# Adding the experts' first bias on VectorE behind the turn, with GELU behind it, and moving two shifts from GpSimd to VectorE

## The edit

The first bias is no longer a matmul. `hidden` starts its own accumulation; ScalarE copies the hidden values out without GELU (`h_copy`); they are turned; VectorE adds the bias, laid out with hidden features on the partitions (`b1T`), as it takes the turned values out of PSUM (`h_turn`); ScalarE then applies GELU in place (`gelus`), and `expert_out` waits for that. In ScalarE's list of a step `gelus(s)` stands behind `c_turn(s - 2)` and ahead of `h_copy(s + 1)`. The biases come in by two transfers instead of one. The shifts of rows 6 and 7 of the second sequence go from GpSimd to VectorE, and each of VectorE's shifts 4 to 7 now stands ahead of `xsT_tiles(0, j)`.

```diff
-        bhl = sb("bhl", [P, HID + D], F32R)
+        b2hl = sb("b2hl", [P, D], F32R)
+        b1T = sb("b1T", [P, NG, HC, GE])
...
-        ON_POOL = [(0, 2), (0, 3), (0, 6), (0, 7), (1, 6), (1, 7)]
+        ON_POOL = [(0, 2), (0, 3), (0, 6), (0, 7)]
...
-            sp.dma_start(bdup[:], a["p_bias"]).then_inc(m["in_phi"], 16)
+            sp.dma_start(bdup[:], a["p_b2"]).then_inc(m["in_phi"], 16)
+            sp.dma_start(b1T[:], a["p_b1"]).then_inc(m["in_b1"], 16)
...
                 xs_factors(0, j)
-            for x in ON_POOL[4:]:
-                shift(*x)
...
-            def hidden_bias(g):
+            def hidden(g):
+                r = g % RING
                 if g >= 1:
-                    pe.wait_ge(m["hid_gelu"], g)
+                    pe.wait_ge(m["hid_copied"], g)
                 else:
                     pe.wait_ge(m["xs_norm"], PAIRS + 1)
-                pe.wait_ge(m["pick_ready"], g + 1)
-                mm(bank(0)[:, 0:HID], pick[:, g % PB, :], bhl[:, 0:HID], start=True, stop=False, skip_group_check=True)
-
-            def hidden(g):
-                r = g % RING
...
-                                  w1r[r][:, 3 * (j // 2) + j % 2 + half, :], start=False, stop=(half == 1),
+                                  w1r[r][:, 3 * (j // 2) + j % 2 + half, :], start=(half == 0), stop=(half == 1),
...
             def out_bias(g):
+                pe.wait_ge(m["pick_ready"], g + 1)
...
             def expert_out(g):
                 r = g % RING
                 pe.wait_ge(w2_loaded[r], loaded(g))
-                pe.wait_ge(m["hT_ready"], g + 1)
+                pe.wait_ge(m["hT_gelu"], g + 1)
...
-                if s + 1 < NG:
-                    hidden_bias(s + 1)
                 if 0 < s < NG:
                     out_bias(s)
...
-            def gelus(g):
+            def h_copy(g):
                 act.wait_ge(m["hid_filled"], g + 1)
                 if g >= 2:
                     act.wait_ge(m["hT_filled"], g - 1)
-                sc.activation(hs[:, g % 2, :], bank(0)[:, 0:HID], ACT.Gelu).then_inc(m["hid_gelu"], 1)
+                sc.copy(hs[:, g % 2, :], bank(0)[:, 0:HID]).then_inc(m["hid_copied"], 1)
+
+            def gelus(g):
+                act.wait_ge(m["hT_ready"], g + 1)
+                h = hT[:, g % 2].rearrange("p c r -> p (c r)")
+                sc.activation(h, h, ACT.Gelu).then_inc(m["hT_gelu"], 1)
...
-            gelus(0)
+            h_copy(0)
             for j in range(2, PAIRS):
                 xs_norm(1, j)
             for s in range(NG + LAG + 1):
                 if LAG - 2 <= s < NG + LAG - 2:
                     c_turn(s - LAG + 2)
+                if s < NG:
+                    gelus(s)
                 if s + 1 < NG:
-                    gelus(s + 1)
+                    h_copy(s + 1)
                 if s < NG and s % 2 == 0:
                     y_even(s)
...
             for j in range(PAIRS):
+                shift(1, 4 + j)
                 xsT_tiles(0, j)
-                if j < 2:
-                    shift(1, 4 + j)
...
             def h_turn(g):
                 dve.wait_ge(m["hT_filled"], g + 1)
                 if g >= 2:
                     dve.wait_ge(m["y_filled"], g - 1)
-                v.tensor_copy(hT[:, g % 2].rearrange("p c r -> p (c r)"), bank(1)[:, 0:HC * P]).then_inc(m["hT_ready"], 1)
+                if g == 0:
+                    dve.wait_ge(m["in_b1"], 16)
+                v.tensor_tensor(hT[:, g % 2].rearrange("p c (e r) -> p c e r", e=GE),
+                                bank(1)[:, 0:HC * P].rearrange("p (c e r) -> p c e r", c=HC, e=GE),
+                                bc(b1T[:, g].unsqueeze(3), [P, HC, GE, NB * NP]), ALU.add).then_inc(m["hT_ready"], 1)
```

More of the change, by code:

```diff
@@ L235, in build @@
         self_ = sb("self_", [P, NE + NB], where=biases)
-        bdup = sb("bdup", [P, HID + D], where=biases)
+        bdup = sb("bdup", [P, D], where=biases)
         gm = sb("gm", [P, NT], where=biases)
@@ L244, in build @@
         tables.close()
-        sb("beyond", [P, W1N + W2C - NE - NB - HID - D - 2 * NT - 4 * NP - 4 * KV], where=biases)
+        sb("beyond", [P, W1N + W2C - NE - NB - D - 2 * NT - 4 * NP - 4 * KV], where=biases)
         kv = [sb(f"kv{part}", [rows, KV], F32R, biases) for part, rows in (("Ah", P), ("Al", P), ("B1", P), ("B2", DB + 2))]
@@ L284, in bank @@
             return ps[:, k:k + n, :].rearrange("p k c -> p (k c)")
-        names = """in_ids in_tok in_wp in_attn in_mix in_phi v_chain a_chain p_chain x1l_zeroed
+        names = """in_b1 in_ids in_tok in_wp in_attn in_mix in_phi v_chain a_chain p_chain x1l_zeroed
               ones_ready half_ready mask_ready cnt_filled cnt_ready front_stats front_rstd xh_ready xT_filled xh_copied xl_ready
@@ L296, in build @@
             l_copied lmax_ready c_exp top_ready ctop_ready bias_ready pick_ready d_shifted d_shifted_v d_exp dispatched pair_done xs_stats
-            xs_rstd top_turned col_max ctop_filled xs_norm xsT_filled xsT_ready hid_filled hid_gelu hT_filled hT_ready y_filled
+            xs_rstd top_turned col_max ctop_filled xs_norm xsT_filled xsT_ready hid_filled hid_copied hT_filled hT_ready hT_gelu y_filled
             y_ready cT_filled cT_copied ct_lo y_split v_added yp_filled yp_taken ri_ready c_normed_a c_normed_v stored""".split()
@@ L1223, in hidden_T @@
             def hidden_T(g):
-                pe.wait_ge(m["hid_gelu"], g + 1)
+                pe.wait_ge(m["hid_copied"], g + 1)
                 if g >= 1:
@@ L1237, in out_bias @@
                     pe.wait_ge(m["xs_norm"], PAIRS + 3)
-                mm(bank(2)[:, 0:D], pick[:, g % PB, :], bhl[:, HID:HID + D], start=True, stop=False, skip_group_check=True)
+                mm(bank(2)[:, 0:D], pick[:, g % PB, :], b2hl[:], start=True, stop=False, skip_group_check=True)
             def expert_out(g):
@@ L1291, in _ @@
             pe.wait_ge(m["bias_ready"], 1)
-            hidden_bias(0)
             hidden(0)
@@ L1952, in beside @@
                     v.tensor_copy(halves[:], self_[:, NE:NE + NB])
-                    link(v.tensor_copy(bhl[:], bdup[:]))
-                    v.tensor_tensor(bhl[NE:P, :], bdup[NE:P, :], f(bhl[NE:P, :]), ALU.subtract).then_inc(m["bias_ready"], 1)
+                    link(v.tensor_copy(b2hl[:], bdup[:]))
+                    v.tensor_tensor(b2hl[NE:P, :], bdup[NE:P, :], f(b2hl[NE:P, :]), ALU.subtract).then_inc(m["bias_ready"], 1)
             def z_tile(i):
@@ L2217, in packed @@
     p_ln = p_ln[:, :, place]
-    p_bias = np.concatenate([b1, b2], axis=1)
-    p_bias = np.concatenate([p_bias, p_bias], axis=0)
+    p_b1 = b1.reshape(ng, EXPERTS, P, hid // P).transpose(2, 0, 3, 1)
+    p_b2 = np.concatenate([b2, b2], axis=0)
     c_sel = np.concatenate([np.eye(ne, dtype=np.float32)] * 2, axis=0)
@@ L2222, in packed @@
     c_sel = np.concatenate([c_sel, first, 1.0 - first], axis=1)
-    packs = {"p_w1": p_w1, "p_w2": p_w2, "p_ln": p_ln, "p_bias": p_bias, "c_sel": c_sel}
+    packs = {"p_w1": p_w1, "p_w2": p_w2, "p_ln": p_ln, "p_b1": p_b1, "p_b2": p_b2, "c_sel": c_sel}
     return {n: np.ascontiguousarray(v) for n, v in packs.items()}
```

## The program it belongs to

```python
logits = jnp.einsum('bmd,npd->bmnp', x, phi_n)
D = jax.nn.softmax(logits, axis=1)
C = jax.nn.softmax(logits.reshape(bsz, m, n * p), axis=-1)
Xs = jnp.einsum('bmd,bmnp->bnpd', x, D)
hdn = _layernorm(Xs, ln_g[:, None, :], ln_b[:, None, :])
hdn = jnp.einsum('bnpd,ndh->bnph', hdn, w1) + b1[:, None, :]
hdn = jax.nn.gelu(hdn, approximate=False)
Ys = jnp.einsum('bnph,nhd->bnpd', hdn, w2) + b2[:, None, :]
Y = jnp.einsum('bsd,bms->bmd', Ys.reshape(bsz, n * p, d), C)
```

## Where the time went without the edit

| what | value |
|---|---|
| median of 3 runs | 426.64 us (426.57 to 428.3) |
| profiled execution: its own time, its span | 428.21 us, 426.4 us |
| PE busy | 412.2 us, 97% of the span |
| DVE, ACT, POOL busy | 314.0, 250.2, 165.9 us |
| granted TensorE clock, mean | 0.999 of full |

### One profiled run, no edit

How to read it: one execution, slowest core, us unless ns; L and a number is a source line. 1 busy time by engine, 2 the same in 40 slices (tenths; PEclk the granted TensorE clock), 3 DMA queues, 4 the chain that set the end, 5 groups by cost and what they waited for, 6 DMA issues and landing times.

```text
span 426.4 us, 8502 instructions
## 1 busy us (share of the span) xinstructions
PE 412.2 (97%) x3106; PEld 343.3 (81%) x3106; DVE 314.0 (74%) x842; ACT 250.2 (59%) x454; POOL 165.9 (39%) x235
## 2 busy tenths in 40 slices
PE   8899999999999999999999999999899999999996
PEld 5577767788899898888889888899775778778796
DVE  6799973885799798878888987677876555445464
ACT  4687744798545457644225757988768543453320
POOL 5886110774311942200003870023633945545200
PEclk9999999999999999999999999999999999999999
DMA  3226300201000000000000050007629999994005
GB/s 105 62 65 209 102 2 10 102 2 31 2 1 2 0 2 0 3 0 2 0 2 3 0 221 2 1 2 280 275 102 374 423 423 422 419 422 194 2 2 148
DMA packets 9880, 47.07 MB, mean 110 GB/s; under 512 B 1584, under 2 KB 4272, under 8 KB 5616
## 3 DMA queue, kind: packets, MB, share of 16 engines
q1 hardware_dynamic: 7584, 43.21, 26.0%
q0 software_dynamic: 864, 2.36, 1.9%
q10 hardware_dynamic: 1392, 0.96, 0.7%
HBM read 44.96 MB, written 1.57 MB: 109 GB/s over the span
## 4 chain that ended last, share of the span: by engine, by line
PE 85%; DVE 5%; ACT 3%; POOL 3%; issue 2%; DMA 0%; ACTq 0%; POOLq 0%; DVEq 0%
PE ps L1113 8%; PE ps L1217 5%; PE ps L1043 5%; PE ps L1284 5%; PE ps L1246 4%; PE ps L1263 3%; PE ps L1022 3%; PE ps L1047 3%; PE ps L1278 3%; PE ps L1287 2%; PE ps L811 2%; PE ps L712 2%; PE ps L1093 2%; PE ps L1094 2%; PE ps L1096 2%
## 5 line engine op out<-in xcount | busy, mean ns | idle before, releaser
L2162 DVE TENSOR_TENSOR res<-ps,res 128x192 f32<-128x192 f32 x112 | 35.5, 353 | 32.5 <-PE ps L1287 26.6
L581 POOL TENSOR_SCALAR ve<-mv 128x1 f32<-128x1 f32 x32 | 10.7, 336 | 83.3 <-DVE mv L1989 53.4
L1517 ACT CAST et<-ps 128x512 fp32r<-128x512 f32 x32 | 17.2, 591 | 35.0 <-PE ps L1022 35.0
L1509 ACT ACTIVATE zz<-zz,nmx 128x1024 f32<-128x1024 f32 x16 | 18.4, 1152 | 19.5 <-DVE nmx L1965 19.4
L1640 ACT CAST ech<-ps 128x1024 fp32r<-128x1024 f32 x12 | 12.2, 1013 | 29.5 <-PE ps L1263 29.5
L1284 PE MATMUL ps<-yh,ech 128*128 128x384 f32 x96 | 28.2, 374 | 0.0
L2004 DVE CUSTOM_DVE_ANT_0 ec<-ps,zero 128x1024 f32<-128x1024 f32 x16 | 19.5, 1221 | 9.2 <-PE ps L1097 9.2
L1043 PE MATMUL ps<-V,et 128*128 128x384 f32 x128 | 25.3, 339 | 0.4 <-ACT et L1517 0.4
L1972 DVE TENSOR_TENSOR etl<-ps,et 128x512 fp32r<-128x512 f32 x32 | 20.6, 684 | 6.2 <-ACT et L1517 6.1
L641 POOL TENSOR_TENSOR xve<-xve,mhalf 128x2 f32<-128x2 f32 x8 | 7.4, 921 | 43.5 <-DVE xve L2079 43.5
L1217 PE MATMUL ps<-w1r,xsT 128*32 128x384 f32 x256 | 24.0, 492 | 0.0
(11 more groups left out here) (329 smaller groups left out, 1314.8 us busy)
## 6 DMA issues: line engine op xcount, KB each, us to landing
w1r<-in_p_w SPq DMA_DIRECT2D x16, 1152.0 KB, 10.2
w2r<-in_p_w SPq DMA_DIRECT2D x16, 1152.0 KB, 8.7
phT<-in_p_phi SPq DMA_DIRECT2D x1, 1024.0 KB, 4.7
wT<-in_p_qkv SPq DMA_DIRECT2D x1, 774.0 KB, 4.5
out<-res SPq DMA_DIRECT2D x3, 192.0 KB, 2.9
out<-res ACTq DMA_DIRECT2D x3, 192.0 KB, 3.5
wpn<-in_p_wpn SPq DMA_DIRECT2D x1, 516.0 KB, 4.1
wpT<-in_p_wp SPq DMA_DIRECT2D x1, 512.0 KB, 3.8
```

What stands on the lines that cost most here:

```text
L1509: sc.activation(zz[:, i % 2, :], zz[:, i % 2, :], ACT.Exp, bias=nmx[:, i:i + 1], accum_out=rsum[:, i:i + 1]).then_inc(m["e_ready"], 1)
L2162: v.tensor_tensor(res[:, i, :], bank(5 + q % 3)[:, part * D:(part + 1) * D], res[:, i, :], ALU.add).then_inc(m["yp_taken" if part or tp == ...
```

## Measured

New time over old: 1.0182, so slower.

| | before | after |
|---|---|---|
| median | 426.72 us | 434.70 us |
| lowest and highest execution | 426.57 to 428.3 us | 434.52 to 434.76 us |
| profiled execution: its time, its span | 428.21 us, 426.4 us | 434.52 us, 432.7 us |
| ratio, 95% interval | | 1.0182, 1.017 to 1.0194 |

The change makes the kernel 8.0 us slower; 430.4 us was forecast, with a range of 428.2 to 432.4. The profiled execution of before took 1.5 us more than the median of before, so the two traces differ by 6.3 us of span, not by 8.0.

What follows compares the result with a forecast made beforehand. TensorE was taken to set the time where the change acts, with ScalarE only having to be in time. The sum was 426.6 - 2.1 + 3.0 + 2.5 + 0.8 - 0.4 = 430.4 us, range 428.2 to 432.4.

Steps and rivals of the forecast that it cites:

- the right sign: Whole kernel: slower, with a chance of 0.8, against 0.13 for the same and 0.07 for faster.
- both gains: Expert loop: 16 bias matmuls leave TensorE's list, 3.1 us; dispatch stage: TensorE's waits for exponentials go, 2.1 us.
- The failed step: Expert loop: size of TensorE's new wait for GELU behind both combine-weight copies, 5.9 us net over the loop.
- A middle step grows by 0.33 us net: Expert loop, steps 5 to 13: second product starts at about 376.8, not 376.49, saved bias included; 3.0 us together.
- The chain of the two copies: Middle step, ScalarE: copies start at 374.44 and 375.35, GELU at 376.27, taking 0.49; product at about 376.8.
- The last two steps have one copy only and gain 0.2 us each: Expert loop, last two steps: only one combine-weight copy stands ahead of GELU; 0.4 us less in the sum.
- Steps 2 to 4 grow by 2.5 us: Expert loop: no combine product (about 0.5 us) fills the time behind the turns; 0.85 us more per step.
- Steps 0 and 1 grow by 0.8 us: Expert loop, first two steps: ScalarE's normalisations stand ahead of GELU, about 0.4 us more each.
- The bias matmuls are worth 0.2 us each: Expert loop: the bias matmul leaves TensorE's list 16 times, each a slot of 0.2 us; 3.1 us in all.
- The shifts on VectorE bring 2.1 us: Dispatch stage: with all shifts on VectorE at 1.22 us each, exponentials are ready in time and TensorE's 2.1 us wait goes.
- The base: Whole kernel: the sum starts from 426.6 us for the kernel before and takes off the 2.1 us of waiting.
- The rival in the prediction: Expert loop: GELU ready before the next group's first product ends, every step; only both gains remain, 421.5 us; no separate chance.

## Looking back

### Why the prediction was wrong

The prediction named the right cause and the right sign: GELU would stand behind ScalarE's copies of the turned combine weights, TensorE would wait for it in nearly every step, and that would outweigh both gains. It gave 430.4 us; the measured median is 434.7 us.

**The main cause of the outcome is GELU's place in ScalarE's list.** In a middle step of the expert loop ScalarE waits for TensorE's turned combine weights, copies them twice (1.0 us each), and only then does the GELU that the expert's second product waits for, although its input has been ready for 2.3 us. With GELU moved ahead of the two copies, and nothing else changed, the kernel took 425.8 us instead of 434.7 us, TensorE's waits for GELU's output fell from 8.9 to 1.7 us, and a middle step from 6.85 to 6.20 us. The Trainium skill, page "TensorE: Matmul & The Clock Gate", section "Architectural detail: the array is 16× 32×32, not 1× 128×128", says that ScalarE's queue is strictly first in, first out; the trace agrees, with the input ready at 377.26 us and GELU started at 379.53 us, behind the copies.

The failed step is the size of this wait, which the prediction put at 5.9 us net over the loop, where the loop grew by 9.2 us. Step by step, each length taken from one start of a second product to the next:

- *A middle step grows by 0.33 us net, for nine steps: 3.0 us.* Measured 0.46 us each, 4.2 us together: the second product starts 1.94 us behind the first instead of 1.32, less the 0.18 us of the bias matmul. The chain of the two copies was sized rightly (1.81 us from the start of the first to GELU, 1.83 forecast), but GELU out of SBUF took 0.54 us, not the 0.49 us of the old one out of PSUM, the product started 0.14 us behind its end, not 0.05, and took 1.12 us to the next operation instead of 1.08. Each is small; nine steps multiply them to 1.2 us.
- *The last two steps have one copy only and gain 0.2 us each.* They lost 0.16 and 1.03 us. This is the largest single miss in the loop, 1.6 us. The last group has no next group whose first product would cover the copy and GELU: TensorE goes from the turns nearly straight to the second product, and waits 0.95 us. The prediction counted only that one copy falls away there, not that the cover does too. In the step before it the one copy left also waits for a combine product that frees its buffer: it starts at 405.71 us, 0.6 us behind the end of the turns, and GELU at 406.62 us is again late.
- *Steps 2 to 4 grow by 2.5 us, as no combine product stands behind their turns:* measured 2.65. Right; here the missing cover was seen.
- *Steps 0 and 1 grow by 0.8 us:* measured 1.15, 0.88 of it in step 0, where a normalisation of 1.02 us that starts at 317.51 us stands ahead of GELU.
- *The bias matmuls are worth 0.2 us each, 3.1 us.* With the first bias left out and GELU in its old place the kernel took 423.3 us, 2.3 us less than with the shifts alone changed. The slot is 0.18 us, and in steps 1 to 3 a missing matmul gains nothing.
- *The shifts on VectorE bring 2.1 us.* With them alone changed the kernel took 425.6 us beside 428.3: 2.7 us. The collision of the two engines was the right mechanism, the size 0.6 us too small: TensorE's products show 2.1 us of waiting for the late exponentials, its weight loads 2.7 us. That all shifts go to VectorE was not needed for it: with GpSimd keeping its two shifts and only VectorE's order changed, the waits were gone too, and the kernel took 426.0 us beside 428.9. This miss goes the other way and cancels part of the others.
- *The base.* The forecast took its 2.1 us of waiting from an execution of 428.2 us and subtracted them from a median of 426.6 us. The later executions of before, at 428.2 us and up, show this gain; what the executions at 426.6 us held was never seen in a trace, and stays open. Between medians the change costs 8.0 us, between the traces 6.3.

Together, over the forecast: 3.3 us more in the loop, 0.8 us more gain ahead of it (the loop's start came 2.9 us earlier, not 2.1), and 1.6 us by the base, as 430.4 + 3.3 - 0.8 + 1.6 = 434.5 us. That this adds up to the measured time rests on the traces, both for the loop and for its start; why the base differs is not explained. The range reached 2 us upward, and the miss in the loop alone was 3.3 us.

The rival in the prediction, that GELU would be ready in every step before TensorE came to the product (421.5 us), is not what the change did, but what moving GELU ahead of the two copies makes of it in the middle steps. Even so that kernel (425.8 us) is no faster than the one with the shifts alone changed (425.6 us). What its loop saves from step 4 on (1.9 us) it loses in steps 0 to 3 (2.2 us). There TensorE waits 1.0 us for a GELU behind a normalisation on ScalarE, 0.7 us for a GELU behind an addition that VectorE starts late, and 0.9 us for the copy of the next hidden values, which now stands behind the two copies of combine weights.

### What to carry to other kernels

When an operation is moved to another place of an in-order list, write down for each kind of step (first, middle, last) what stands ahead of it there, when that can start, and what the waiting engine still has to do meanwhile; the steps at the ends have less to cover with: the first and the last cost 0.9 and 1.0 us here where a middle step cost 0.46. Put the operation that the bottleneck waits for ahead of copies that have slack: moving GELU ahead of them was worth 8.9 us, nearly four times what the 16 matmuls removed were worth (2.3 us). Before a wait seen in one trace is subtracted from a median, compare that execution's own time with the median.

### What was not expected of the hardware

- **VectorE waited out whole GpSimd operations, but only for some of its own.** In the kernel before, VectorE's shift 5 started 0.03 us behind GpSimd's shift 6 and ended 1.1 us behind it: 3.42 us instead of 1.22. GpSimd's next shift started 0.83 us before that end and took 3.06 us instead of 2.36. With only VectorE's order changed, pairs of operations with two inputs from SBUF took 2.18 and 2.23 us beside GpSimd instead of 0.76, pairs with one input from PSUM 0.75 and 0.74, as ever. The Trainium skill, page "SBUF — State Buffer", section "SBUF: two separate sides", says that a VectorE operation with two inputs from SBUF and a GpSimd one that reads SBUF share a port pair under an exclusive lock, and that the one that starts first has it for its whole instruction while the other blocks; these rows agree.
- **Behind two short waits the clock fell in some executions and not in others.** In the kernel before, TensorE idled 0.93 and 1.16 us within 3 us. In one execution the granted clock stayed at full (2.4 GHz) behind them, in another it was 0.50 (the lower level, 1.2 GHz) from 309 to 312 us, and 1.6 us were lost. In the loop of the changed kernel TensorE idled up to 1.0 us in 14 steps and the clock stayed at full.
- **A product that waited for ScalarE started 0.14 us after the end of GELU** (379.53 + 0.54 against 380.21), while ScalarE's own operations follow each other about 0.1 us before the former's end (377.72 + 1.01 against a start at 378.63).
